# Where the output projection and the next queries' projection stand among a step's score blocks

**Profiler page.** The page is one execution under the profiler, slowest core; times in us unless marked ns, Lnnn a source line. Parts: engine busy times, 40 slices in busy tenths (PEclk is TensorE's granted clock), DMA queues, the critical chain, the costliest instruction groups (busy, mean ns, idle before and its releaser), DMA issues.

```text
span 1160.7 us, 19903 instructions
## 1 busy us (share of the span) xinstructions
PE 1133.6 (98%) x6636; PEld 992.8 (86%) x6636; DVE 890.2 (77%) x2100; ACT 804.6 (69%) x2081; POOL 828.2 (71%) x1094
## 2 busy tenths in 40 slices
PE   8899999999999999999999999999999999999997
PEld 6578888888888888888888888888888888888886
DVE  6687777877787778777787778877777777887774
ACT  4367767766767777776677667677677766776764
POOL 6867767866777677777678676776777766876661
PEclk9999999999999999999999999999999999999999
DMA  7544321441333432343124323234324422321310
GB/s 246 127 129 108 74 64 46 128 102 45 74 85 84 105 73 58 106 110 73 42 69 126 94 55 73 62 103 109 74 45 120 108 65 48 73 65 46 73 55 28
DMA packets 185661, 97.76 MB, mean 84 GB/s; under 512 B 138324, under 2 KB 171348, under 8 KB 183512
## 3 DMA queue, kind: packets, MB, share of 16 engines
q1 hardware_dynamic: 175688, 62.15, 22.1%
q0 software_dynamic: 9728, 34.08, 10.3%
q10 hardware_dynamic: 144, 0.26, 0.1%
HBM read 77.60 MB, written 18.87 MB: 83 GB/s over the span
## 4 chain that ended last, share of the span: by engine, by line
PE 82%; DVE 8%; ACT 4%; POOL 4%; DMA 1%; issue 1%; SPq 0%; DVEq 0%; POOLq 0%
PE ps_r L286 12%; PE ps_r L287 11%; PE ps_r L288 11%; PE ps_s L452 10%; PE ps_s L286 6%; PE ps_o L286 6%; PE ps_s L287 6%; PE ps_s L288 6%; PE ps_o L288 6%; PE ps_o L287 6%; PE ps_r L419 2%; DVE prob L858 1%; ACT prob L610 1%; POOL rs L993 1%; POOL wqkv_lo L1032 1%; ACT pT_hi L623 1%
## 5 line engine op out<-in xcount | busy, mean ns | idle before, releaser
L610 ACT ACTIVATE prob<-prob,neg_max,rs 128x640 f32<-128x640 f32 x256 | 236.5, 924 | 147.2 <-DVE neg_max L864 147.2
L858 DVE CUSTOM_DVE_ANT_0 prob<-ps_s,mask 128x640 f32<-128x640 f32 x256 | 209.0, 816 | 121.1 <-PE ps_s L288 118.4
L987 POOL TENSOR_SCALAR prob<-prob,inv_sum 128x640 f32<-128x640 f32 x192 | 212.6, 1113 | 65.8 <-DVE inv_sum L869 64.0
L724 DVE TENSOR_TENSOR pT_lo<-ps_s,pT_hi 128x512 fp32r<-128x512 f32 x256 | 164.4, 683 | 24.1 <-ACT pT_hi L623 23.4
L287 PE MATMUL ps_r<-wqkv_lo,x1T_hi 128*128 128x512 f32 (+1 forms) x512 | 173.2, 338 | 0.0
L286 PE MATMUL ps_r<-wqkv_hi,x1T_hi 128*128 128x512 f32 (+1 forms) x512 | 173.2, 338 | 0.0
L288 PE MATMUL ps_r<-wqkv_hi,x1T_lo 128*128 128x512 f32 (+1 forms) x512 | 173.1, 338 | 0.0
L623 ACT ACTIVATE pT_hi<-ps_s 128x512 fp32r<-128x512 f32 x256 | 139.6, 600 | 46.4 <-PE ps_s L452 46.3
L452 PE MATMUL ps_s<-eye,prob 128*128 128x128 f32 x1280 | 164.2, 275 | 5.4 <-ACT prob L615 3.3
L452 PEld LDWEIGHTS ps_s<-eye,prob 128*128 128x128 f32 x1280 | 148.3, 141 | 24.6 <-ACT prob L615 5.2
L286 PE MATMUL ps_s<-kT_hi,qT_hi 128*128 128x320 f32 x512 | 159.0, 311 | 0.3 <-DVE qT_lo L724 0.3
(11 more groups left out here) (170 smaller groups left out, 2837.3 us busy)
## 6 DMA issues: line engine op xcount, KB each, us to landing
k_bounce<-kv_raw SPq DMA_DIRECT2D x64, 256.0 KB, 2.6
k_blocks<-k_bounce SPq DMA_DIRECT2D x256, 64.0 KB, 4.3
wqkv_raw<-wqkv SPq DMA_DIRECT2D x8, 1536.0 KB, 8.7
wo_raw<-wo SPq DMA_DIRECT2D x8, 1024.0 KB, 6.5
out<-acc SPq DMA_DIRECT2D x8, 256.0 KB, 2.4
wo_raw<-WT SPq DMA_DIRECT2D x4, 256.0 KB, 4.2
acc<-x SPq DMA_DIRECT2D x1, 1024.0 KB, 5.4
kv_raw<-kv,idx POOLq DMA_INDIRECT x64, 5.0
```

The costliest lines, as they stand in the source:

```text
L610: nc.scalar.activation(prob[:, h], prob[:, h], ACT.Exp, scale=rs[:, b % 2, h:h + 1], bias=neg_max[:, h:h + 1], accum_out=row_sum[:, h:h + ...
L724: return v.tensor_tensor(dst, whole, hi.bitcast(F32), ALU.subtract)
L858: v.tensor_tensor_reduce(out=prob[:, h].rearrange("p (a n) -> p a n", a=2), in0=ps_s[:, 2 * (h % 2):2 * (h % 2) + 2, 0:NH], in1=mask[:, b] ...
L987: q.tensor_scalar(prob[:, h], prob[:, h], inv_sum[:, h:h + 1], 1.0, ALU.mult, ALU.mult).then_inc(prob_pool, 1)
```

**Old kernel.**

| | before |
|---|---|
| median of 3 runs | 1163.08 us (1163.05 to 1163.7) |
| profiled execution | 1162.6 us, span 1160.7 us |
| TensorE (PE) busy | 1133.6 us, 98% |
| VectorE (DVE) busy | 890.2 us, 77% |
| ScalarE (ACT) busy | 804.6 us, 69% |
| GpSimd (POOL) busy | 828.2 us, 71% |
| chain that ended last | PE 82%, DVE 8%, ACT 4%, POOL 4%, DMA 1% |

**Computes.**

```python
q, k, v = (x @ W.T for W in (Wq, Wk, Wv))   # 32 query heads, 8 key heads, 128 wide
q, k = rope(rmsnorm(q, q_norm_w), pos), rope(rmsnorm(k, k_norm_w), pos)
k_all = concat([k_cache[block_table], k], axis=1)   # 512 cached keys + 128 new ones
v_all = concat([v_cache[block_table], v], axis=1)
scores = einsum('bqhd,bkhd->bhqk', q, repeat(k_all, 4)) * SCALE
probs = softmax(where(valid, scores, -1e30))
x = x + einsum('bhqk,bkhd->bqhd', probs, repeat(v_all, 4)).reshape(b, s, 4096) @ Wo.T
```

**Modification.** A flag `late` is true in all steps but `b == 1` and the very first. In `late` steps TensorE makes the output projection ahead of the third head's scores, and the next queries' projection behind the fourth's. ScalarE copies the queries behind the fourth exponential, GpSimd rotates them behind the third normalisation, and VectorE splits the attention output first of all, and accumulates the projected output ahead of its part of the rotation. In the last step of a group, which had the order before, two orders of VectorE change: the weight split stands behind the maxima, and the accumulation is earlier.

```diff
@@ tensor
-                    if bn == 0:
+                    late = b != 1 and not (first and b == 0)
+                    if late:
                         pe.wait_ge(o_lo, s)
                         project_out()
                     elif project_next:
                         project_q(bn, None)
                     scores(s, b, 2)
                     scores(s, b, 3)
-                    if bn == 0 and project_next:
-                        project_q(bn, g + 1)
+                    if late and project_next:
+                        project_q(bn, g + 1 if bn == 0 else None)
                     if project_next:
                         project_kv(bn)
-                    if bn == 0:
+                    if late:
                         pass
                     elif finish_before:
@@ scalar
+                    late = b != 1 and not (first and b == 0)
                     exp(s, b, 0)
                     if project_next:
                         cache_hi(s + 1, bn)
                     exp(s, b, 1)
-                    if project_next and bn:
+                    if project_next and not late:
                         copy_q(s + 1)
                     exp(s, b, 2)
                     exp(s, b, 3)
-                    if project_next and bn == 0:
+                    if project_next and late:
                         copy_q(s + 1)
                     normalise(s, 3)
@@ vector
-                    if bn == 0:
+                    late = b != 1 and not (first and b == 0)
+                    if late:
                         split_o(s - 1)
                     maximum(s, b, 0)
-                    if finish_before and bn:
+                    if finish_before and not late:
                         split_o(s - 1)
@@
-                    if bn == 0:
-                        if project_next:
-                            split_wqkv(g + 1, (1,))
+                    if late:
                         inverse(s, 1)
                         maximum(s, b, 2)
                         maximum(s, b, 3)
+                        if bn == 0 and project_next:
+                            split_wqkv(g + 1, (1,))
                         inverse(s, 2)
                         inverse(s, 3)
+                        accumulate(s - 1, (b - 1) % B)
                         if project_next:
                             rope_q2(s + 1, bn)
@@
-                    if finish_before:
+                    if late:
+                        pass
+                    elif finish_before:
                         accumulate(s - 1, (b - 1) % B)
@@ gpsimd
                     normalise(s, 0)
-                    if bn:
+                    late = b != 1 and not (first and b == 0)
+                    if not late:
                         rope_q1(s + 1, bn)
                     normalise(s, 1)
                     normalise(s, 2)
-                    if bn == 0 and project_next:
+                    if late and project_next:
                         rope_q1(s + 1, bn)
```

**Predicted.** TensorE was taken to bound the kernel where the change acts. 1163 us plus 56 for 47 longer steps minus 7 for seven last steps gave 1212 us; a lean to less growth made it 1206 us, range 1182 to 1221.

**Effect.** The edit cost 5.7% of the run time.

The changed kernel takes 1229.35 us (1226.59 to 1231.1, 4 runs) against 1163.07 us: slower by 66.3 us, a ratio of 1.0567 with a 95% interval of 1.0549 to 1.0585.

A forecast was written before the change was run, and what follows sets the result against it.

The forecast's parts named there:

- TensorE has nothing to win from the move in an ordinary step: Ordinary steps of 16.77 us, TensorE without gaps: moving a projection removes no work there, so no gain.
- the chain from the copy through GpSimd's work on the key: Newly changed steps: ScalarE's copy of q at 9.28 us, then 5.78 us until GpSimd has the rotated key, at 15.06 us.
- the sum: Whole kernel: 1163 us plus 56 us for 47 grown steps minus 7 us for seven last steps of groups, 1212 us.
- nothing splits weights in a newly changed step: Newly changed steps: no weight splitting there, so the copy of q was taken at 9.28 us.
- the sum's main term: The 47 newly changed steps, each about 1.2 us longer: 56 us added.
- The growth of a step: Newly changed step: about 1.2 us longer, key ready at 15.06 us against TensorE's turn for it at 13.87 us.
- the other terms: Newly changed step: copy of q at 9.28 us, 5.78 us to the key, 2.90 us fixed behind the key's transpose.
- The lean to a smaller growth: Newly changed steps: GpSimd's rotation may overlap VectorE's less, so 0.7 us a step suffices; forecast 1206 us, not 1212.
- The gain of 1.0 us in the last step of a group: Seven last steps that project ahead: weight splitting and accumulation leave the way, 18.98 to about 17.97 us, 7 us in all.
- The other side: Undelayed copy, chain hidden behind the transposes: changed steps stay 16.77 us, about 1148 us; faster by over 0.2% had chance 0.08.

**Why the prediction was wrong in its size.**

The main cause: in 47 of the 64 steps the change puts the next queries' projection behind the fourth head's scores, so that ScalarE's copy of q starts 9.31 us into a step in place of 5.77, and the rotated queries and key reach TensorE after their turn. The key's own projection ends later too: its copy starts 10.74 us into a step in place of 9.73. TensorE stops twice, 0.46 us for the queries and 0.37 us for the key, and each of these steps takes 18.21 in place of 16.77 us. With the key's transpose moved behind the third product with v, and the queries' cosine product moved to VectorE, 46.7 of the 66.3 us came back (1182.6 us) with the projections left where the change had put them. With TensorE's old order and only the copy and rotation made late, the kernel took 1197.7 us, 34.3 us more than before. A further order of the work behind the scores was no gain (1192.0 us), so the last 19.5 us are placed for the most part, at a first product with v that starts 0.40 us late, but were not removed.

- That TensorE has nothing to win from the move in an ordinary step: right. From the first score to the first transpose of the probabilities it takes 10.54 us before, after, and with further edits (10.55 and 10.54).
- That the chain from the copy through GpSimd's work on the key sets the step: right, and 5.78 us was measured as 5.81. The copy was put at 9.28 us and came at 9.31. The queries' side, which the sum left out, stands close behind: with only the key's transpose moved away a step still took 17.66 us.
- That nothing splits weights in a newly changed step does not hold for two steps of a group. VectorE splits weights at 625.45 us, at the end of the step ahead of a group's last, and ScalarE at 656.34 us in a group's first. Both kinds of step take 18.2 us like the others, so the sum did not suffer.
- The step that failed is the sum's main term. The growth of a step was mis-sized, 1.2 against 1.44 us. The sum ended when GpSimd had the key and began again at TensorE's transpose; between them lie 604.99 - 604.84 = 0.15 us. With 0.03, 0.03 and 0.04 us in the other terms this makes 0.25 us, in 47 steps about 11.7 us.
- The lean to a smaller growth, because GpSimd's rotation might overlap VectorE's less: wrong, and worth 6 us. The overlap is the same in the new steps, 1.51 and 1.52 us for the two products, as in the last steps of groups before (1.50 and 1.51).
- The gain of 1.0 us in the last step of a group was mis-sized: 18.98 to 18.54 is 0.44 us. The prediction let the weight split leave the way; put behind the maxima, it ends (633.77 + 0.95 = 634.72) too late for the last quarter of the queries' projection, which starts at 634.77. The projection takes 635.57 - 632.46 = 3.11 us there in place of 2.79. The other 0.24 us are those of the growth, as the same chain through the key ends this step. Over 7 steps the shortfall is 3.9 us. Nor was the new order needed for an earlier copy of q in this step: with VectorE's old order there, and only the copy and rotation of the other steps made late, it started 9.31 us into the step and the step took 18.25 us; in the changed kernel it starts at 9.63, before the change at 10.08. The longer step ahead is enough to make it earlier.
- The other side, a chain that hides wholly behind the transposes (1148 us), did not come: the key was ready 15.12 us into a step, and its turn in an ordinary step came at 13.87.

VectorE's weight split in a group's last step of the changed kernel, and the matmul of TensorE that stood behind it:

```profile
633.77 0.95 DVE L726 TENSOR_TENSOR wqkv_lo<-wqkv_raw,wqkv_hi 128x768 fp32r<-128x768 f32 x1
```

```profile
634.77 0.50 PE L286 MATMUL ps_r<-wqkv_hi,x1T_hi 128*128 128x512 f32 x1
```

The forecast of 1206 us and these three corrections, 6 + 11.7 + 3.9, make 1227.6 of the measured 1229.35 us. The range, up to 1221 us, ended below that: it had taken 1.2 us a step as nearly the most.

**What to carry to other kernels.**

Where the busiest engine runs without gaps, a new order of its own work has nothing to win there, and can cost, as here 1.44 us a step. Ask what each result of a moved piece feeds, and add up the chain from there to the engine's next use of it, with the hand-over at each change of engine, against the time left to that use. A step elsewhere in the trace that already has the new order prices it, if each of its peculiarities is followed to where it goes.

**What the runs showed of the hardware that was not expected.**

With the queries' sine products on VectorE cut to 8 columns, the second of them, a product of two SBUF operands, took 1.28 us beside a GpSimd product of 1.28 us, and ended 0.03 us after it, while its twin just ahead of it took 0.17 us. So VectorE is not slowed here in proportion to its own work: it waits for the other's whole instruction. This agrees with the Trainium skill, "SBUF — State Buffer", section "Who interferes with whom": a VectorE instruction with two SBUF inputs contends with a GpSimd instruction that reads SBUF. With all three of the queries' products on VectorE they took 0.69, 0.42 and 0.42 us.

TensorE's busy time rose from 1133.6 to 1166.2 us with the same 6636 matmuls. A matmul in a dense row overlaps the next (128x512 ones start 0.23 us apart and are shown 0.39 us long), and behind a stop the first one shows 0.50 us; so the busy time, as this profile counts it, hides a part of a stop. The two visible waits are 0.83 us of a step's 1.44.
